# AdaLN transformer layer on eight cores: modulation sums by TensorE in a prologue over twelve x tiles, row-wise storing of the gates, and a later place for strip 3 in the first feed-forward rounds

**Profiler page.** One profiled execution on the slowest core, in us unless ns is written; L12 is line 12 of the kernel. 1 busy time (PEld: TensorE's weight loads), 2 busy tenths in 40 slices (PEclk: granted clock), 3 DMA queues, 4 the chain that ended last, 5 costly groups with the idle time before them and its releaser, 6 DMA issues.

```text
span 4374.4 us, 63426 instructions; the slowest of 8 cores (4367.6 to 4374.4 us)
## 1 busy us (share of the span) xinstructions
PE 4160.8 (95%) x23536; PEld 2139.2 (49%) x23536; DVE 1754.1 (40%) x3294; ACT 923.5 (21%) x1008; POOL 244.1 (6%) x468
## 2 busy tenths in 40 slices
PE   0699999999998999899999999999999999999999
PEld 0466666666654444344444444444444444444444
DVE  6733333333323664145145145145145145135135
ACT  1344444554444443000000000000000000000000
POOL 1011111111100000000000000000000000000000
PEclk9899999999999999999999999999999999999999
DMA  9634444444316234648548548548648648637636
GB/s 208 149 49 62 45 64 66 62 59 57 40 39 144 89 115 88 115 141 228 89 138 230 95 137 222 103 135 215 112 127 220 116 118 224 120 109 224 128 97 212
DMA packets 152920, 545.50 MB, mean 125 GB/s; under 512 B 20784, under 2 KB 86576, under 8 KB 103728
## 3 DMA queue, kind: packets, MB, share of 16 engines
q0 software_dynamic: 66240, 184.58, 27.5%
q1 hardware_dynamic: 86384, 356.86, 26.9%
HBM read 574.65 MB, written 151.27 MB: 166 GB/s over the span
## 4 chain that ended last, share of the span: by engine, by line
PE 91%; DVE 3%; DMA 3%; issue 2%; ACT 1%; DVEq 0%; SPq 0%; ACTq 0%; POOLq 0%
PE PS L484 20%; PE PS L397 20%; PE PS L475 20%; PE PS L273 10%; PE PS L324 5%; PE PS L269 5%; PE PS L310 5%; PE PS L448 4%; DMA M<-wmod 1%; DVE M L763 1%; DMA M<-maskT 1%; PE PS L342 1%; DVE bnst L614 1%; ACT M L563 1%; DMA R<-x 0%
## 5 line engine op out<-in xcount | busy, mean ns | idle before, releaser
L484 PE MATMUL PS<-R 128*128 128x512 bf16 x4096 | 927.3, 379 | 14.2 <-DVE M L727 14.2
L475 PE MATMUL PS<-R 128*128 128x512 bf16 x4096 | 926.6, 379 | 2.6 <-DMA R<-wgu 2.6
L397 PE MATMUL PS<-M,R 128*128 128x512 bf16 x4096 | 894.3, 379 | 1.8 <-DVE R L732 1.8
L727 DVE TENSOR_TENSOR M<-PS,M 128x512 bf16<-128x512 f32 x256 | 177.1, 692 | 1441.9 <-PE PS L484 1402.2
L563 ACT ACTIVATE M<-PS,gtmp 128x1024 bf16<-128x1024 f32 x512 | 567.7, 1114 | 547.4 <-PE PS L310 547.4
L582 ACT ACTIVATE M<-PS 128x512 bf16<-128x512 f32 x256 | 152.7, 597 | 2464.7 <-PE PS L475 2443.8
L484 PEld LDWEIGHTS PS<-R 128*128 128x128 bf16 x4096 | 400.9, 98 | 499.0 <-issue 16.6
L475 PEld LDWEIGHTS PS<-R 128*128 128x128 bf16 x4096 | 400.8, 98 | 486.7 <-issue 5.5
L397 PEld LDWEIGHTS PS<-M,R 128*128 128x128 bf16 x4096 | 400.8, 98 | 485.2 <-issue 2.3
L273 PE MATMUL PS<-R,M 128*128 128x512 bf16 x2048 | 482.9, 380 | 0.0
L746 DVE TENSOR_TENSOR PS<-PS,M 128x512 f32<-128x512 f32 x512 | 358.1, 699 | 128.2 <-PE PS L397 126.1
(11 more groups left out here) (89 smaller groups left out, 1581.0 us busy)
## 6 DMA issues: line engine op xcount, KB each, us to landing
acc<-M SPq DMA_DIRECT2D x91, 1024.0 KB, 5.4
M<-acc SPq DMA_DIRECT2D x85, 1024.0 KB, 8.6
R<-wgu POOLq DMA_DIRECT2D x64, 1024.0 KB, 11.3
R<-acc SPq DMA_DIRECT2D x43, 1024.0 KB, 8.6
acc<-R SPq DMA_DIRECT2D x37, 1024.0 KB, 5.4
M<-wmod POOLq DMA_DIRECT2D x256, 128.0 KB, 3.6
M<-maskT SPq DMA_DIRECT2D x256, 128.0 KB, 5.1
M<-wd POOLq DMA_DIRECT2D x64, 512.0 KB, 16.6
```

The costliest lines, as they stand in the source:

```text
L397: mm = e.matmul(bank(4 + k % 4), hid[:, b, i * 128:(i + 1) * 128], wd[b][:, n * 512:(n + 1) * 512], start=(b == 0), stop=(b == GRP - 1))
L475: mm = e.matmul(bank(2 * (r % 2)), gu[b % 3][:, 0, dc, :], h2T[:, dc, strip * 512:(strip + 1) * 512], start=(dc == 0), stop=(dc == 15))
L484: mm = e.matmul(bank(2 * (r % 2) + 1), gu[b % 3][:, 1, dc, :], h2T[:, dc, strip * 512:(strip + 1) * 512], start=(dc == 0), stop=(dc == 15))
L727: e.tensor_mul(um[r % 2], bank(2 * (r % 2) + 1), mrep[r % 8]).then_inc(s_um, 1)
```

**Old kernel.**

- measured, three runs: 4390.94 (median), 4375.06, 5196.98 us
- profiled execution, its own time: 4376.05 us
- its span on the slowest core (core 5): 4374.4 us (cores from 4367.6 to 4374.4)
- mean granted TensorE clock of the cores: 0.992 to 0.993
- busy: PE, VectorE (DVE), ScalarE (ACT): 95%, 40%, 21%
- first 1/40 of the span (109 us), PE busy: 0 tenths
- second 1/40, PE busy: 6 tenths
- chain that ended last: PE 91%, DVE 3%, DMA 3%, issue 2%

**Computes.**

```python
mod = (_silu(c) @ wmod).reshape(8, 6, 1, 2048)        # wmod: 2048 x 12288
sa, ca, ga, sb, cb, gb = (mod[:, i] for i in range(6))
ga = (2 * (ga >= 0) - 1) * jnp.maximum(jnp.abs(ga), 0.25)   # gb likewise
h = _layernorm(x, axis=-1) * (1 + ca) + sa
x = x + ga * attn(h, w_qkv, w_out)                    # 16 heads of 128, softmax over 2048 keys
h = _layernorm(x, axis=-1) * (1 + cb) + sb
# ffn: router silu(h @ w1.T) @ w2.T, the top 16 of 64 blocks of 128 form a mask,
# hidden = silu(h @ gate.T) * (h @ up.T) * mask, out = hidden @ down.T
x = x + gb * ffn(h)
```

**Patch.** The modulation sums of sa and ca become TensorE matmuls: c is loaded as rows, transposed to columns and put through silu, and each of 32 weight tiles (re-laid on the host, so that each holds 16 blocks with the summed feature on the partitions) gives 16 matmuls with a one-column moving operand. Twelve x tiles have buffers at once, so strips 0 to 2 are normalised ahead; from step 6 of 16 on, their transposes for one or two dc, their evictions and the fills of strip 0 follow each step. x transposes there use two PSUM banks instead of four, since the other ones hold the six running fills. The evictions of the first fills move from VectorE to ScalarE. Strip 3 is loaded when the transposes of the others are nearly done. The broadcast c and its silu, which the 256 later pieces need, come at the end of the prologue. Both gates are computed after slot 412, transposed on TensorE into 32 rows of 128, and stored once. In the feed-forward rounds, rounds 0 to 8 are blocks 0 to 2 by strips 0 to 2, and strip 3 of those blocks follows in rounds 9 to 11.

```diff
@@ -47,6 +47,8 @@
         for s in range(NSLOT):
             if self.has_tr(s):
                 self.tr[self.tr_of(s)] = self.take()
+            if s == 464:
+                self.gate = self.take()
             if s % 2 == 0:
                 f = self.at(s)
                 if f:
@@ -96,9 +98,10 @@
 def ffn_round(r):
 
 
-    first = ((0, 0), (0, 1), (0, 2), (1, 0), (1, 1), (1, 2), (0, 3), (1, 3))
-    if r < 8:
-        return first[r]
+    if r < 9:
+        return divmod(r, 3)
+    if r < 12:
+        return r - 9, 3
     G, q = divmod(r, 32)
     if q < 20:
...
+def first_dcs(step):
+
+    return range((step - 6) * 8 // 5, (step - 5) * 8 // 5) if step >= 6 else ()
+
...
     combT = R2.rearrange("p (c t) -> p c t", c=16)
     h2T = combT
     x_a = [R2[:, 4096 * j:4096 * (j + 1)].bitcast(F32) for j in range(8)]
+    x_a += [R1[:, 24576 + 4096 * j:28672 + 4096 * j].bitcast(F32) for j in range(2)]
...
     wv = [mb(51328 + 8192 * j, 4096).rearrange("p (c j) -> p c j", c=16) for j in range(2)]
     wm = [mb(67712 + 1024 * j, 512) for j in range(4)]
     silu_rep = mb(71808, 2048)
-    wm_p = [mb(4096 + 4096 * j, 2048) for j in range(8)]
-    c_rep = x_a[7]
+    wm_p = [mb(4096 + 4096 * j, 2048).rearrange("p (c j) -> p c j", c=16) for j in range(8)]
+    c_rep = x_a[4]
+    c_rows = parts[0:32, 0:128]
 
     xs = [mf(b, 2048) for b in (51328, 59520, 4096, 20480, 12288)]
...
@@ -266,14 +280,22 @@
                 e.wait_ge(s_wqk[w % 3], 16 * (w // 3 + 1))
         for dc in range(first, last):
             if kind == "v":
-                mm = e.matmul(dst[:, 0:256], hT[:, dc, b * 128:(b + 1) * 128], wv[a % 2][:, dc, :],
+                mm = e.matmul(dst[:, 0:256], hT[:, b // 4, dc, (b % 4) * 128:(b % 4) * 128 + 128], wv[a % 2][:, dc, :],
                               start=(dc == 0), stop=(dc == 15))
             else:
                 w = 2 * a + (kind == "k")
-                mm = e.matmul(dst, wqk[w % 3][:, dc, :], hT[:, dc, b * 512:(b + 1) * 512],
+                mm = e.matmul(dst, wqk[w % 3][:, dc, :], hT[:, b, dc, :],
                               start=(dc == 0), stop=(dc == 15))
         if last == 16:
             mm.then_inc(s_u, 1)
+
+    def pe_gate_tr(e):
+
+        u = FILL.gate
+        e.wait_ge(s_ue, u - 1)
+        e.wait_ge(s_gc, 2)
+        e.matmul(bank(6 + u % 2)[0:32, 0:128], gcol, identf, start=True, stop=True, is_transpose=True
+                 ).then_inc(s_u, 1)
 
     def pe_head_tr(e, qi):
         u = FILL.tr[qi]
@@ -286,15 +308,50 @@
         mm.then_inc(s_u, 1)
 
     def pe_x_tr(e, t, strip, dc):
-        if t >= 4:
-            e.wait_ge(s_ta if t % 2 == 0 else s_td, (t - 4) // 2 + 1)
+
+        bk = t % 4 if t >= 48 else t % 2
+        if t in (50, 51):
+            e.wait_ge(s_ue, 4)
+        elif t >= 2:
+            back = t - 4 if t >= 52 else t - 2
+            e.wait_ge(s_ta if t % 2 == 0 else s_td, back // 2 + 1)
         for k in range(4):
             i = 4 * strip + k
             if dc == 0:
                 e.wait_ge(s_xh, i + 1)
-            mm = e.matmul(bank(t % 4)[:, k * 128:(k + 1) * 128], x_a[i % 8][:, dc * 128:(dc + 1) * 128],
+            mm = e.matmul(bank(bk)[:, k * 128:(k + 1) * 128], x_a[i % 12][:, dc * 128:(dc + 1) * 128],
                           identf, start=(k == 0), stop=(k == 3), is_transpose=True)
         mm.then_inc(s_t, 1)
+
+    def pe_mod(e, dc):
+
+        if dc >= 2:
+            e.wait_ge(s_ca1, dc - 1)
+        for half in range(2):
+            m = 2 * dc + half
+            e.wait_ge(s_wmp[m % 8], 16 * (m // 8 + 1))
+            for kc in range(16):
+                mm = e.matmul(bank(6 + dc % 2)[:, half:half + 1], wm_p[m % 8][:, kc, :], silu_col[:, kc:kc + 1],
+                              start=(half == 0 and kc == 0), stop=(kc == 15), skip_group_check=True)
+        mm.then_inc(s_mod, 1)
+
+    def pe_first_fills(e, dc):
+
+        if dc == 0:
+            e.wait_ge(s_wv[0], 16)
+            e.wait_ge(s_wqk[0], 16)
+            e.wait_ge(s_wqk[1], 16)
+        e.wait_ge(s_ta if dc % 2 == 0 else s_td, 3 * dc // 2 + 1)
+        for k in range(4):
+            mm = e.matmul(bank(2 + k // 2)[:, (k % 2) * 256:(k % 2) * 256 + 256],
+                          hT[:, 0, dc, k * 128:(k + 1) * 128], wv[0][:, dc, :],
+                          start=(dc == 0 and k % 2 == 0), stop=(dc == 15), skip_group_check=True)
+            if dc == 15:
+                mm.then_inc(s_u, 1)
+        for k in range(2):
+            mm = e.matmul(bank(4 + k), wqk[k][:, dc, :], hT[:, 0, dc, :], start=(dc == 0), stop=(dc == 15))
+            if dc == 15:
+                mm.then_inc(s_u, 1)
 
...
@@ -400,25 +457,32 @@
 
     def pe(e):
         e.wait_ge(s_con, 4)
-        t = 0
-        for dc in range(NDC):
-            for strip in range(2):
-                pe_x_tr(e, t, strip, dc)
-                t += 1
-        u = 0
-        for strip in range(4):
-            if strip >= 2:
+        e.wait_ge(s_cc, 32)
+        e.matmul(bank(0)[:, 0:32], c_rows, identf[0:32, 0:32], start=True, stop=True, is_transpose=True
+                 ).then_inc(s_ct, 1)
+        e.wait_ge(s_silu, 1)
+        for step in range(NDC):
+            pe_mod(e, step)
+            for dc in first_dcs(step):
+                for strip in range(3):
+                    pe_x_tr(e, 3 * dc + strip, strip, dc)
+                if dc:
+                    pe_first_fills(e, dc - 1)
+        pe_first_fills(e, 15)
+        e.wait_ge(s_ca1, 16)
+        u = 6
+        for strip in range(1, 4):
+            if strip == 3:
                 for dc in range(NDC):
-                    pe_x_tr(e, t, strip, dc)
-                    t += 1
-            done = (32, 32, 48, 64)[strip]
-            e.wait_ge(s_ta, done // 2)
-            e.wait_ge(s_td, done // 2)
+                    pe_x_tr(e, 48 + dc, 3, dc)
+            e.wait_ge(s_ta, 32 if strip == 3 else 24)
+            e.wait_ge(s_td, 32 if strip == 3 else 24)
             for k in range(4):
                 pe_fill(e, u + k, "v", 0, 4 * strip + k, 0, 16)
             pe_fill(e, u + 4, "q", 0, strip, 0, 16)
             pe_fill(e, u + 5, "k", 0, strip, 0, 16)
             u += 6
+        e.wait_ge(s_ue, 24)
 
         e.wait_ge(s_one, 2)
         pe_scores(e, 0)
...
     def act_xhat(e, i):
-        act_root(e, i, s_var, s_rt)
+        if i in (0, 12):
+            act_root(e, i, s_var, s_rt)
+        if i not in (11, 15):
+            act_root(e, i + 1, s_var, s_rt)
         e.wait_ge(s_ln, i + 1)
-        e.activation(x_a[i % 8], x_a[i % 8], AF.Identity, scale=rstd[:, i:i + 1], bias=nmr[:, i:i + 1]
+        e.activation(x_a[i % 12], x_a[i % 12], AF.Identity, scale=rstd[:, i:i + 1], bias=nmr[:, i:i + 1]
                      ).then_inc(s_xh, 1)
 
     def act_x_ev(e, t, strip, dc):
         e.wait_ge(s_t, t + 1)
         e.wait_ge(s_ca1, dc + 1)
-        e.activation(hT[:, dc, strip * 512:(strip + 1) * 512], bank(t % 4), AF.Identity,
+        e.activation(hT[:, strip, dc, :], bank(t % 4 if t >= 48 else t % 2), AF.Identity,
                      scale=ca1[:, dc:dc + 1], bias=modv[:, dc:dc + 1]).then_inc(s_ta, 1)
+
+    def act_fill_ev(e, strip, j):
+
+        u = 6 * strip + j
+        e.wait_ge(s_u, u + 1 if strip else (2, 2, 4, 4, 5, 6)[j])
+        if strip:
+            src = bank(6 + u % 2)
+        else:
+            src = bank((2, 2, 3, 3, 4, 5)[j])[:, 256 * (j % 2) if j < 4 else 0:]
+        if j < 4:
+            e.activation(vv[0][:, 4 * strip + j, :, 0:128], src[:, 0:256].rearrange("p (a c) -> p a c", a=2),
+                         AF.Copy).then_inc(s_ue, 1)
+        else:
+            dst = (qT if j == 4 else kT)[0]
+            e.activation(dst[:, strip * 512:(strip + 1) * 512], src, AF.Copy).then_inc(s_ue, 1)
 
...
     def act(e):
+        e.wait_ge(s_ct, 1)
+        e.activation(silu_col, bank(0)[:, 0:16], AF.Silu).then_inc(s_silu, 1)
+        for i in range(12):
+            act_xhat(e, i)
+        for t in range(0, 48, 2):
+            act_x_ev(e, t, t % 3, t // 3)
+        for j in range(6):
+            act_fill_ev(e, 0, j)
+        for j in range(4):
+            act_fill_ev(e, 1, j)
+        act_xhat(e, 12)
+        act_fill_ev(e, 1, 4)
+        act_xhat(e, 13)
+        act_fill_ev(e, 1, 5)
+        act_fill_ev(e, 2, 0)
+        act_fill_ev(e, 2, 1)
+        act_xhat(e, 14)
+        act_fill_ev(e, 2, 2)
+        act_fill_ev(e, 2, 3)
+        act_xhat(e, 15)
+        act_fill_ev(e, 2, 4)
+        act_fill_ev(e, 2, 5)
+        for dc in range(0, 16, 2):
+            act_x_ev(e, 48 + dc, 3, dc)
+        for j in range(6):
+            act_fill_ev(e, 3, j)
         e.wait_ge(s_c, 16)
         e.activation(silu_rep, c_rep, AF.Silu).then_inc(s_silu, 1)
-        for i in range(8):
...
@@ -751,50 +850,33 @@
     def dve(e):
         c = Chain(e, s_dv)
         e.memset(gtmp[:, 31:32], EXP_BIAS).then_inc(s_con, 1)
-        e.wait_ge(s_silu, 1)
-        t = 0
-        for m in range(32):
-            dc, half = divmod(m, 2)
```

(174 more changed lines are left out.)

**Effect.** Faster: a run takes 1.4% less time than it did.

The changed kernel takes 4324.38 us (median of four runs, fastest 4324.10). Its ratio to the kernel before is 0.9855 with a 95% interval of 0.9819 to 0.9892, so it is faster by 1.1 to 1.8%. Executions in which the cores of a die ran at a lower granted clock are left out of every comparison here; where that left too few runs for an interval, the text gives the times one by one.

A forecast was written before the change was run, and what follows sets the result against it. TensorE was taken to bound the kernel, so only its idle stretches could be won: 21 + 8 + 13 = 42 us off about 4376, so 4334 us. The slower case was about 4409 us, within 2%; over 2% faster needed 88 us, judged out of reach.

The forecast's parts named there:

- 21 us in the prologue: Prologue: first scores near 230 us instead of 251.39, a gain of about 21 us.
- 8 us by contiguous gate stores: Attention: contiguous rows remove 5.24 us of idle and about 3 us of slow matmuls behind the scattered gate store.
- 13 us by the later place of strip 3: Feed-forward round 8: strip 3 in rounds 9 to 11 wins back 13 of 15.7 us of mask wait and slow matmuls.
- the modulation sums would end no earlier: Prologue: DMA is full, so the sums end at about 152 us, no earlier than before; the gain lies behind them.
- 152 for the end of the sums: Prologue: wmod tiles, x tiles, wv and wqk take 99 + 38 + 13 = 150 us, so sums end at about 152.
- 8 of tail: Prologue, behind the sums: 8 us of tail remain before the first scores.
- 42 of fills: Prologue, behind the sums: three strips of fills remain, 42 us.
- 14 of transposes: Prologue, behind the sums: one strip of transposes remains, about 14 us.
- 4 of tables: Prologue, behind the sums: silu and exp tables take some 4 us before the first scores.
- a TensorE that lags at a low clock: Prologue steps 6 to 15: TensorE may fall behind DMA, at clock 0.65 and with two transpose banks; 8 us allowed.
- the 3 us for weight block 3: Feed-forward: the rest of 15.7 us beyond the 13 won goes to weight block 3, its buffer free three rounds later.
- The way to a slower kernel: Prologue: one-column matmuls at low clock make each step 15 us instead of 7.5; prologue 75 us later, about 4409 us.

**Why the prediction was right.**

The forecast was 4334 us, from three gains: 21 us in the prologue, 8 us by contiguous gate stores, 13 us by the later place of strip 3. The kernel took 4324.38 us. The direction, the three places and their order of size were right; the total gain of 42 us was 9 us short of the 51.5 that the traces show.

The main cause of the faster time is the prologue: the first attention scores start at 222.5 us instead of 251.1 (medians of the eight cores), 28.6 of the 51.5 us; with the new prologue alone, and the old gate stores and round order, the kernel took 0.9944 times the time before (0.9913 to 0.9974), about 24 us less.

**What DMA bounds, and what follows it.** The prediction said that the modulation sums would end no earlier, since DMA was full before (share 1.02), and that the gain would come from work moved under that stretch. That was so. The gain lies behind the sums. In the old kernel 94 us of TensorE's order (157.3 to 251.4) followed the transposes of two strips: four strips of fills, two strips of transposes, and their waits. In the new one 58 us (165.7 to 224.1, core 7) follow the steps: three strips of fills with 44 us, one of transposes with 8.8 and its wait, and some 6 us of other waits. That is 36 us less behind a point that comes 8.4 us later, together 27 us on this pair of cores.

The forecast had the first scores at 230 us and they came at 224.1, but its terms were off both ways. Its parts (152 for the end of the sums, 8 of tail, 42 of fills, 14 of transposes, 4 of tables) add up to 220, not to the 222 it gave. Measured on core 7: DMA had moved the last wmod tile at 156, not 152; the last sum ran at 158.30, 2 us behind, where 8 were set aside for a TensorE that lags at a low clock (its clock was 1.00 from 100 to 140 us and 0.91 to 160, and its waits for evictions of 0.6 to 0.8 us fitted between the tiles); the tail took 8 and the fills 44; the last strip's transposes took 8.8 instead of 14; the two tables, put at 4 us ahead of the scores, cost nothing there, as ScalarE loads the first at 223.59 us, when the scores start:

```profile
223.59 1.28 ACT L652 ACT_TABLE_LOAD   x1
```

Three waits for ScalarE's evictions, 5.5 us together, were not in the sum. That misses of 2 to 6 us in both directions left the sum only 6 us off is luck; that the work moved under the transfers is the mechanism as forecast.

**Why the fills were nearly free there.** With the fills of strip 0 taken out of the steps and run behind them, the last transposes of the steps started only 2 us earlier (162.2 against 164.1 us, medians), the fills took 14 us on their own, and the first scores came 8.4 us later.

**What VectorE had to do with it.** The prediction treated the move of the sums to TensorE as neutral, because DMA was full anyway. That was a gap, though it did not spoil the sum. With the old load of VectorE (32 multiplies of 2.3 us) put beside TensorE's sums, the first scores came 22.2 us later and the kernel took 4344.99 us. So most of the prologue's gain exists only because VectorE is free. In the new order the evictions of three strips stand behind these sums in VectorE's own order, and TensorE's transposes wait for them. The run puts the load into one order of instructions; whether another order would have hidden more of it was not tried. The 8.4 and 22.2 us overlap and are not shares of the 28.6; the other parts of the new prologue, as the twelve x buffers and the evictions on ScalarE, were not measured by themselves.

**The floor after the change.** With half of the wmod tiles left out of DMA (50 us of transfers at 3.1 us a tile) the first scores came only 17.2 us earlier. In that run the 16 transposed blocks, no longer bound by DMA, took 3.6 us each. So the new prologue is nearly balanced: DMA paces it until the last x tile has landed (82 us), and from then on the wmod tiles (20 of 3.1 us, 62 us) and the chain of transposes and evictions (16 of 3.6 us, 58 us) need nearly the same time.

**Gate stores, predicted 8 us.** Attention became 8.1 us shorter (medians). With the old stores put back into the changed kernel it became 12.1 us longer. The prediction counted one stall, the one behind the first store; there were two. The second, behind gb's store, is in the old trace as idle that waits for nothing:

```profile
1206.96 0.61 PE L310 MATMUL PS<-M 128*128 128x512 bf16 x2 [3.37 <-issue]
```

The size still came out, by luck: the two stalls, with the slow matmuls behind them, differ by core. Attention took 1117.8 us on the core that the prediction read, 1115.3 in the median of the eight, and 1107.2 after the change. Two things held TensorE up: with the old stores put back, 26.4 us of TensorE's idle in attention (all eight cores together) were put down to issue and 34.9 us to VectorE, which waited for the held-up pieces of wmod. The page "DMA: Bandwidth & Descriptors" of the Trainium skill, section "Specifications", asks for at least 512 B in a transfer for the full rate and says that below this the DMA engine does a read-modify-write. The traces agree that such stores are dear, while no run here shows the read-modify-write itself: the page of the profile counts 4080 fewer packets under 512 B after the change (20784 to 16704), about two stores of 2048 elements of four bytes, and behind the first old store DMA moved only 2 to 17 GB/s from 494.5 to 507 us, while loads of wmod pieces took 19.1 us from issue to landing (3.3 us in the median of the changed kernel's page).

**Strip 3 in rounds 9 to 11, predicted 13 of 15.7 us.** The feed-forward part became 15.6 us shorter. With the old round order put back a wait of 14.80 us before the second half of round 8 was there again, and this part was 13.5 us longer; what made the other 2 us is open. The term that failed is the 3 us for weight block 3, whose buffer is freed three rounds later: round 12 started with no wait.

**The way to a slower kernel.** It was that 512 one-column matmuls would run so slowly that a step took 15 us. A tile's 16 matmuls took 0.56 us together, and the two tiles of a step 0.94 us, so nothing near 15 us came up.

**What to carry to other kernels.**

Where a stage is bound by DMA, count what could run under it rather than how to shorten it: here the sums ended 17 us later and the kernel was 51 us faster. An engine that seems harmless because a transfer hides it is not so once other work is put behind it in its own order; free it first, then move the work. Give an "issue" wait close behind a scattered store the same attention as one for a semaphore.

**What the runs showed of the hardware.**

Scattered stores of 2048 elements of four bytes (8 KB in all) held up TensorE with no semaphore involved: idle put down to issue of 3.37 us in the kernel before and of 4.70 and 4.41 us with the stores put back, up to 7.7 us on some cores of the kernel with the new prologue alone, ending 22 to 28 us after a store was issued, and none of more than 0.2 us in attention with contiguous rows.

The Trainium skill, "Runtime: NRT & Kernel Launch", section "Instruction fetch mechanics", says that a sequencer fetches its instructions by a DMA queue of its own, in blocks of 16 KiB or 256 instructions, and that this is mostly hidden. The traces agree on the block: DMA queue 8 carries 203 instruction fetches of 16 KB in the changed kernel, against TensorE's 48100 matmuls and weight loads. With contiguous rows one came every 13.5 us of attention in the median and never more than 20 us after the one before, and it was hidden. Over the first scattered store, in the kernel with the stores put back, the next one came 25 to 28 us after the one before on the six cores that lost time, and 21 and 22 us on the two that lost none. Of the 19 idles of more than 0.9 us put down to issue in the two kernels with the old stores put back, 18 ended 0.8 to 1.5 us after such a fetch. The record does not name the engine that queue 8 serves, so that it is TensorE's follows from these times and the count.

The cost of these stores differs by core: with them put back six cores lost 12 to 19 us of attention and two lost none, with the same instructions. Why the fetches and the pieces of wmod were held up less on some cores is open.

Sixteen loads of 128 x 128 weights, each with a matmul of one column, took 0.56 us, 35 ns a pair, even right after some 5 us of idle.
